# Graph sums of two message-passing stages: window sums added in SBUF by VectorE instead of stored and reloaded through DRAM

**Trace summary.** The page is one execution under the profiler, slowest core; times in us unless marked ns, Lnnn a source line. Parts: engine busy times, 40 slices in busy tenths (PEclk is TensorE's granted clock), DMA queues, the critical chain, the costliest instruction groups (busy, mean ns, idle before and its releaser), DMA issues. The chain is left out here.

```text
span 4688.2 us, 66600 instructions
## 1 busy us (share of the span) xinstructions
PE 3550.5 (76%) x20836; PEld 3053.2 (65%) x20836; DVE 1653.5 (35%) x5500; ACT 1105.6 (24%) x2321; POOL 3186.4 (68%) x3331
## 2 busy tenths in 40 slices
PE   1877777777777777777996277777877887878778
PEld 1877777777777777776885155666656666656666
DVE  6434434343434344335666122222222222222222
ACT  3111111111111111114663022222222222222222
POOL 4777777777777777761222777777777777777771
PEclk7988989899888888998998578888888888888889
DMA  6344444444444444441112544444444444444441
GB/s 187 114 122 120 122 120 119 123 120 122 120 120 119 123 120 122 120 115 54 54 47 73 157 118 127 121 129 121 123 125 124 125 123 126 121 127 121 128 122 37
DMA packets 241546, 542.24 MB, mean 116 GB/s; under 512 B 61676, under 2 KB 108990, under 8 KB 241476
## 3 DMA queue, kind: packets, MB, share of 16 engines
q0 software_dynamic: 155392, 430.52, 33.4%
q10 hardware_dynamic: 50316, 66.06, 4.2%
q1 hardware_dynamic: 35768, 44.79, 3.0%
HBM read 481.66 MB, written 59.48 MB: 115 GB/s over the span
## 5 line engine op out<-in xcount | busy, mean ns | idle before, releaser
L1691 POOL DMA_INDIRECT ring<-table,index x1616 | 1540.4, 953 | 512.8 <-issue 477.0
L696 POOL DMA_INDIRECT ring<-xn,index x1588 | 1513.8, 953 | 489.2 <-issue 477.6
L824 PE MATMUL bank<-spare,ring 128*128 128x160 f32 x6448 | 1119.1, 336 | 502.6 <-DMA ring<-xn,index 438.4
L824 PEld LDWEIGHTS bank<-spare,ring 128*128 128x128 f32 x6448 | 1042.9, 217 | 560.1 <-issue 369.9
L1886 PE MATMUL bank<-ring,acc 128*32 128x264 f32 x3232 | 333.6, 582 | 373.2 <-DMA ring<-table,index 373.2
L1760 ACT ACTIVATE ework<-bank,bn 128x256 f32<-128x256 f32 x800 | 408.4, 561 | 633.3 <-PE bank L1907 450.5
L902 DVE TENSOR_SCALAR spare<-cell,scal 128x160 f32<-128x160 f32 x1612 | 509.3, 377 | 0.0
L1886 PEld LDWEIGHTS bank<-ring,acc 128*32 128x32 f32 x3232 | 152.9, 154 | 505.0 <-issue 495.0
L1907 PE MATMUL bank<-acc,wa 128*128 (+1 forms) x1600 | 430.3, 416 | 46.7 <-ACT acc L1751 46.7
L719 ACT COPY nodes<-bank 128x256 f32<-128x256 f32 x101 | 37.6, 372 | 1692.7 <-PE bank L838 1692.7
L1907 PEld LDWEIGHTS bank<-acc,wa 128*128 128x128 f32 x1600 | 324.2, 209 | 160.8 <-issue 108.5
(11 more groups left out here) (272 smaller groups left out, 3491.0 us busy)
## 6 DMA issues: line engine op xcount, KB each, us to landing
ring<-table,index POOLq DMA_INDIRECT x1616, 2.8
ring<-xn,index POOLq DMA_INDIRECT x1612, 2.8
sums<-acc ACTq DMA_DIRECT2D x101, 132.0 KB, 2.3
sums<-nodes ACTq DMA_DIRECT2D x101, 128.0 KB
acc<-sums ACTq DMA_DIRECT2D x25, 264.0 KB, 2.9
table<-frow SPq DMA_DIRECT2D x24, 264.0 KB, 3.0
nx<-in_x ACTq DMA_DIRECT2D x24, 256.0 KB
nsums<-sums ACTq DMA_DIRECT2D x24, 256.0 KB, 2.8
```

The source lines that it names most:

```text
L696: pool.indirect_dma_start(ring[:, m * BT + t, :], None, k.xn_d, bass.IndirectOffsetOnAxis(ap=index[m][:, t:t + 1], axis=0)).then_inc(got[m ...
L824: ins = pe.matmul(win[q][:, h, :], ring[:, m * BT + q * QUAD + t, h * P:(h + 1) * P], onehot[:, (q * QUAD + t) % HELD, :], start=(t == 0), ...
L1691: pool.indirect_dma_start(ring[:, par * BT + t, :], None, k.table1_d, bass.IndirectOffsetOnAxis(ap=index[par][:, t:t + 1], axis=0)).then_i ...
```

**Old kernel.**

| stretch (us from the start) | what runs | PE busy | DVE busy | ACT busy | POOL busy |
|---|---|---|---|---|---|
| 102 to 2102 | first graph stage | 1515.47 | 815.07 | 294.86 | 1513.35 |
| 2102 to 2124 | its end | 7.93 | 5.50 | 4.06 | 0.20 |
| 2124 to 2560 | router and first experts | 402.38 | 278.87 | 243.37 | 87.00 |
| 2560 to 4594 | second graph stage with second experts | 1526.96 | 469.48 | 499.80 | 1540.41 |
| 4594 to 4626 | last window, last norm | 27.09 | 6.70 | 8.82 | 0.00 |
| 4626 to 4688 | experts of the last group | 51.69 | 13.77 | 18.54 | 0.00 |

**Task.**

```python
x = x + L0_gnn(layernorm(x))   # per edge: w_e * h[src], summed per (relation, dst);
                               # per relation a block-diagonal 256x256 product; summed over 8 relations
x = x + L0_ffn(layernorm(x))   # two of 8 experts, 256 -> 512 -> 256
x = x + L1_gnn(layernorm(x))   # p_e = exp(score); out[dst] = sum(p_e * proj[src]) / sum(p_e), 8 heads
x = x + L1_ffn(layernorm(x))   # all 8 experts, three 256x256 layers each, weighted by gates
```

**Change tried.** The sums of all nodes stay in SBUF, features on partitions and nodes on columns (`k.acc`, and `k.acc_s` for the eight denominators of the second stage), and are set to zero at the start of each graph stage. The window product is taken the other way round, so that its result has features on partitions. VectorE adds it to the columns of its nodes (`add_window`). The stores and loads of sums, the carry product and its one-hot are gone. For each group ScalarE copies the 256 columns out (`keep_columns`), TensorE turns them back into rows in PSUM (`fetch`), and VectorE's norm reads them there. To free a PSUM bank in the second stage, the second expert layer has one bank instead of two, so that each expert's second layer waits until ScalarE has read that of the expert before. Small tiles of the second stage that lay in `k.acc` get SBUF of their own.

```diff
-CARRY = BT
-SPAN = BT + 2
-JOIN = BT + 1
+SPAN = BT + 1
+JOIN = BT
...
+ACOLS = COLS + P
...
+        banks = [a.bank(f"bank0_{i}", BANK) for i in range(7)]
         win = [banks[q][:, 0:H * CELLS].rearrange("p (h c) -> p h c", h=H) for q in range(QUADS)]
-        rows_ps = banks[4][:, 0:D]
+        window_ps = banks[4][:, 0:H * P].rearrange("p (h n) -> p h n", h=H)
+        columns = sums[:].rearrange("f h (t p) -> f h t p", t=PAIR)
+        rows_ps = banks[6].rearrange("p (t d) -> p t d", t=PAIR)
         turn_ps = banks[5].rearrange("p (h t n) -> p h t n", h=H, t=PAIR)
...
-                act.copy(carry_off[:, m:m + 1], k.offs[:, cols(b, 1), CARRY])
                 act.copy(scal[m][:], k.meta[:, :, cols(b * BT, BT)]).then_inc(staged, 1)
 
-            def move_window(b, par):
-                act.wait_ge(done, b + 1)
-                if not (isinstance(b, int) and b == 0):
-                    act.wait_ge(kept, 16 * b)
-                act.copy(nodes[:, par, :], rows_ps).then_inc(moved, 1)
-
-            def keep_window(b, par):
-                _, base = nc.values_load_multi_w_load_instructions(
-                    k.base16[0:1, cols(b, 1)], engines=[act.engine], min_val=0, max_val=COLS - P,
-                    skip_runtime_bounds_check_because="edge_tables clamps every base to 0..COLS-P")
-                act.wait_ge(moved, b + 1)
-                act.dma_start(k.sums0_d[cols(base[0] + AHEAD0, P), :], nodes[:, par, :]).then_inc(kept, 16)
+            def keep_columns(j):
+                act.wait_ge(windowed, STEP0 * j + LAG)
+                if not (isinstance(j, int) and j == 0):
+                    act.wait_ge(turned, j)
+                n = tiles0(j)
+                act.copy(columns[:, :, 0:n, :], k.acc[:, :, cols(first_row(j), n * P)].rearrange(
+                    "f h (p t) -> f h t p", t=n)).then_inc(columns_kept, 1)
...
+                if on_chip and mine and p == NORM0:
+                    keep_columns(j)
                 if window:
-                    move_window(b - 1, (m - 1) % 2)
+                    act.wait_ge(done, b)
                 if gathers and later:
                     stage_index(b + 3, (m + 3) % 4)
                 if window:
                     act.copy(cells[(m - 1) % 4], zero[:].unsqueeze(1).broadcast_to([P, H * RELS, P + NEAR])
                              ).then_inc(cleared, 1)
-                    keep_window(b - 1, (m - 1) % 2)
...
             def weigh(b, m):
-                first = isinstance(b, int) and b == 0
                 pe.wait_ge(added, QUADS * b + quads_of(b))
-                if not first:
-                    pe.wait_ge(moved, b)
-                    pe.wait_ge(carried, b)
-                    pe.matmul(rows_ps, carry_hot[:, m % 2, :], nodes[:, (m - 1) % 2, :], start=True, stop=False,
-                              skip_group_check=True)
+                if not (isinstance(b, int) and b == 0):
+                    pe.wait_ge(windowed, b)
                 for h in range(H):
                     for r in range(RELS):
-                        ins = pe.matmul(rows_ps[:, h * P:(h + 1) * P], cells[m][:, h * RELS + r, 0:P],
-                                        k.wblk[:, h, r, :], start=(first and h == 0 and r == 0),
-                                        stop=(r == RELS - 1), skip_group_check=True)
+                        ins = pe.matmul(window_ps[:, h, :], k.wblk[:, h, r, :], cells[m][:, h * RELS + r, 0:P],
+                                        start=(r == 0), stop=(r == RELS - 1))
                 ins.then_inc(done, 1)
+
+            def fetch(j):
+                pe.wait_ge(columns_kept, j + 1)
+                if not (isinstance(j, int) and j == 0):
+                    pe.wait_ge(xn_made, j)
+                for t in range(tiles0(j)):
+                    for h in range(H):
+                        ins = pe.transpose(rows_ps[:, t, h * P:(h + 1) * P], columns[:, h, t, :], k.ident[:])
+                ins.then_inc(fetched, 1)
...
+                    if on_chip and mine and p == NORM0 and q == 1:
+                        fetch(j)
                     if window and q == (0 if isinstance(b, int) and b == BATCHES - 1 else 2):
                         weigh(b - 1, (m - 1) % 4)
...
-            def carry(b, m):
-                if not (isinstance(b, int) and b < 3):
-                    dve.wait_ge(done, b - 1)
-                dve.tensor_scalar(carry_hot[:, m % 2, :], k.iota[:], carry_off[:, m:m + 1], None, ALU.is_equal
-                                  ).then_inc(carried, 1)
+            def add_window(b):
+                _, base = nc.values_load_multi_w_load_instructions(
+                    k.base16[0:1, cols(b, 1)], engines=[dve.engine], min_val=0, max_val=COLS - P - AHEAD0,
+                    skip_runtime_bounds_check_because="a node's number is below N")
+                dve.wait_ge(done, b + 1)
+                if not (isinstance(b, int) and b == 0):
+                    dve.wait_ge(windowed, b)
+                here = k.acc[:, :, cols(base[0] + AHEAD0, P)]
+                dve.tensor_tensor(here, here, window_ps, ALU.add).then_inc(windowed, 1)
...
+                if on_chip:
+                    dve.wait_ge(fetched, j + 1)
+                else:
+                    dve.wait_ge(s_load, 16 * j + 16)
                 dve.wait_ge(x_load, 16 * j + 16)
-                st.then(dve.tensor_tensor(row, row, sums[:, 0:n, :], ALU.add))
+                st.then(dve.tensor_tensor(row, row, (rows_ps if on_chip else sums)[:, 0:n, :], ALU.add))
...
+                if window:
+                    add_window(b - 1)
                 if mine and p == NORM0:
-                    norm(j)
+                    norm(j, on_chip)
...
+                for h in range(H):
+                    dve.memset(k.acc[:, h, :], 0.0).then_inc(g_ready, 1)
+                dve.wait_ge(g_ready, 5 + H)
...
-        xt, xs = carve(2 * H, GCOLS), carve(H, GCOLS)
-        onehot, carry_hot, join_hot = carve(2 * BT, SLICE), carve(2, P), carve(2, P)
-        slices = carve(ROW1)
-        nodes = [carve(ROW1) for _ in range(2)]
-        xn = carve(GROUP, ROW1)
-        gate_t = carve(GROUP, P, rows=X)
+        xt, xs = a.sb("xt1", [P, 2 * H, GCOLS]), a.sb("xs1", [P, H, GCOLS])
+        onehot, join_hot = a.sb("onehot1", [P, 2 * BT, SLICE]), a.sb("join_hot1", [P, 2, P])
+        slices = a.sb("slices1", [P, ROW1])
+        xn = a.sb("xn1", [P, GROUP, ROW1])
+        columns = xn[:].rearrange("p t d -> p (t d)")[:, 0:H * GCOLS].rearrange("f (h t p) -> f h t p", h=H, t=GROUP)
+        columns_s = a.sb("columns_s1", [HEADS, GROUP, P])
+        gate_t = a.sb("gate_t1", [X, GROUP, P])
...
-        p1, p2 = ([v.rearrange("p (c n) -> p c n", c=CH) for v in banks[i:i + 2]] for i in (2, 4))
+        p1, p2 = ([banks[i].rearrange("p (c n) -> p c n", c=CH) for i in pair] for pair in ((2, 3), (4, 4)))
+        window_ps = banks[0][:, 0:(H + 1) * P].rearrange("p (h n) -> p h n", n=P)
+        rows_ps = banks[5].rearrange("p (t d) -> p t d", t=GROUP)
+        den_ps = fin_ps[:, 0:GROUP * HEADS].rearrange("p (t h) -> p t h", t=GROUP)
...
+                act.copy(slices[:], win).then_inc(sliced, 1)
+
+            def keep_columns(j):
+                act.wait_ge(windowed, STEP * j + LAG)
+                if not (isinstance(j, int) and j == 0):
+                    act.wait_ge(xn_turned, j)
+                act.copy(columns, k.acc[:, :, cols(GCOLS * j, GCOLS)].rearrange("f h (p t) -> f h t p", t=GROUP))
+                act.copy(columns_s[:], k.acc_s[:, cols(GCOLS * j, GCOLS)].rearrange("f (p t) -> f t p", t=GROUP)
+                         ).then_inc(columns_kept, 1)
...
-                        if window:
-                            act.wait_ge(kept, 16 * b)
-                        load_sums(j2)
+                        if on_chip:
+                            keep_columns(j2)
+                        else:
+                            load_sums(j2)
...
-                    pe.wait_ge(moved, b)
+                    pe.wait_ge(windowed, b)
...
             def join(b, par):
-                first = isinstance(b, int) and b == 0
                 pe.wait_ge(sliced, b + 1)
-                ins = pe.matmul(win, join_hot[:, par, :], slices, start=True, stop=first)
-                if not first:
-                    ins = pe.matmul(win, carry_hot[:, par, :], nodes[1 - par], start=False, stop=True)
-                ins.then_inc(windowed, 1)
+                for h in range(H):
+                    pe.matmul(window_ps[:, h, :], slices[:, h * P:(h + 1) * P], join_hot[:, par, :],
+                              start=True, stop=True)
+                pe.matmul(window_ps[0:HEADS, H, :], slices[:, D:ROW1], join_hot[:, par, :], start=True, stop=True
+                          ).then_inc(laid, 1)
+
+            def fetch(j):
+                pe.wait_ge(columns_kept, j + 1)
+                if not (isinstance(j, int) and j == 0):
+                    pe.wait_ge(bias_added, j)
+                for t in range(GROUP):
```

(84 more changed lines are left out.)

31 lines of the change are left out of this document (7 added, 24 removed).

**Forecast.** The prediction took GpSimd's back-to-back gathers to bound both graph stages, leaving only the two ends to change: 4681.75 - 0.8 (first stage's end) + 2 (second stage's end) = about 4683 us, range 4677 to 4691.

**Outcome.** About level: a run takes 0.18% more time than it did.

The kernel after takes 4691.42 us, the median of 35 runs, against 4682.76 us for the kernel before in 35 runs beside them: a ratio of 1.0018, 95% interval 1.0013 to 1.0023. It is 8.7 us slower.

What follows compares the result with a forecast made beforehand.

Steps and rivals of the forecast that it cites:

- Both stages are bounded by GpSimd's gathers, and nothing removed is something it waits for: Both graph stages: 1616 gathers each, about 2030 us a stage; removed store, reload, carry product and one-hot run beside them.
- The additions run beside the gathers, which take 953 ns each as before: Graph stages: one VectorE add of about half a microsecond per batch, plus transposes and copies per group, hidden beside gathers.
- The prediction's sentence on the slower side: Graph stages: adds and zeroing stretch one gather per batch by 0.15 us, 30 us over 202 batches; slower by over 0.2%: 0.11.
- The first stage is unchanged but for its end: First graph stage: the sum holds no term for it except the 0.8 us gain at its end.
- The end of the first stage gains 0.8 us: First stage's end: norm starts near 2113.9 instead of 2114.71, a gain of 0.8 us.
- The forecast mechanism: First stage's end: column copy (0.6 us) after ScalarE's clearing, four transposes (0.7 us) and hand-overs replace waiting for reloaded sums.
- The end of the second stage costs 2 us: Second stage's end: norm starts near 4623.7 instead of 4621.74, moving the turn at 4628.41 by 2 us.
- the steps forecast: Second stage's end: norm needs six transposes, about 1 us, after first-layer products ending at 4622.64; TensorE mostly waits for the turn.
- The second layer's single bank costs nothing: Second expert layer: one PSUM bank costs nothing where ScalarE reads it in 1 us between other products.

**Why the prediction was wrong.**

The prediction was 4683 us, with 4677 to 4691 us as its range and a chance of 0.82 that the time stays within 0.2%. The kernel took 4691.42 us, 8.7 us more than the kernel before beside it. That is 0.4 us above the range; the ratio of 1.0018 lies within the 0.2%, but its interval (1.0013 to 1.0023) is clear of 1. That the miss is so small is luck: a loss of 10 us that the prediction had at nothing was half made up by a gain of 5.5 us that it did not have either.

**The main cause** is a VectorE operation that the change only moved. The one-hot comparison of the second graph stage (128x512, both sources in SBUF, 0.67 us) now runs after the new window adds, 0.5 us later relative to GpSimd's gathers, which come every 1.25 us. A gather that starts while the comparison is running lasts until the comparison is over and then its own 0.95 us, less about 0.07 us: with 0.50 us of the comparison to go a gather took 0.43 us more, with 0.25 us to go 0.18 us more, and with 0.09 us to go 0.02 us more. 74 of 102 comparisons met a gather's start instead of 38, and cost 16.0 us instead of 5.3 us. GpSimd's chain of gathers is the whole length of the stage, so each of these lands in the time.

What counts is the two sources in SBUF, not the comparison: the plain 128x512 adds of the second stage's norm, with both sources in SBUF, hold gathers back in the same way (eight gathers, 3.4 us, in the kernel after), while the add of the first stage's norm, of the same size but with one source in PSUM, was running at 12 gathers' starts and held back none.

With the comparison put back in front of the adds, and all added work kept, the kernel took 4678.39 us, 13 us less (some 9 us of it beside the comparison, 3 us beside the norm's adds, which moved too). With a mere 0.4 us of delay in front of the same comparison in the kernel before, that kernel took 4696.91 us, 13 us more. With the comparison cut into 16 short ones with a per-partition scalar in both kernels, the one with the change took 4677.05 us and the one without it 4680.82 us. So the change's own work costs nothing in the graph stages that these runs can show.

**Step by step:**

- *Both stages are bounded by GpSimd's gathers, and nothing removed is something it waits for.* Right: after the change GpSimd still waits at most 0.3 us for an index, and its idle time moved by 0.2 us.
- *The additions run beside the gathers, which take 953 ns each as before.* This is the step that failed: it put the second stage's gathers at no change, and they cost 10.1 us more. It looked at what GpSimd waits for, and not at what makes a gather longer, nor at what the adds move. The prediction's sentence on the slower side did name stretched gathers, but blamed the adds and the zeroing (30 us, 4712 us). Neither stretches any: 19 of 101 window adds of the second stage were running at a gather's start, and the only gather among them that grew (start 4058.26) also met the comparison, which ran since 4058.21; beside the zeroing, 5.5 us a piece, the gathers took 0.94 to 0.95 us. What stretches them has both sources in SBUF, and it could be seen in the kernel before: its gathers took 953 ns on average, but nine in ten of them 940 to 950 ns.
- *The first stage is unchanged but for its end* (so the sum has it). Wrong in the kernel's favour. Its norm now reads the sums from PSUM. With both sources in SBUF 16 of 25 adds met a gather's start and cost 4.0 us; with one in PSUM 12 of 25 did and cost nothing. The excess of the stage (what its gathers ran over their undisturbed spacing, added up) fell from 9.9 to 4.5 us, 5.5 us by sums taken before rounding; the other 1.5 us lie beside one-hots of 128x160. Every profile of a kernel with the change and the norm reading PSUM has this gain. That the source of the add makes the difference is read from the traces: the one run that aimed at it, with the sums copied to SBUF first, also moved the adds off the gathers' starts and decides nothing.
- *The end of the first stage gains 0.8 us.* It gained nothing: 25.15 and 25.18 us from the last gather to the router. The forecast mechanism worked: the norm started sooner after the last window product (3.49 us after its end instead of 4.94 us). But the last sixteen matmuls before it took 4.09 us instead of 2.41 us. They followed idle time of 2.42 us in the one and 2.40 us in the other, but the granted clock was 0.79 in the stretch 2092 to 2100, a mix of the levels of 1.2 and 2.4 GHz, where the kernel before had 1.00 in the stretch 2098 to 2106, 2.4 GHz throughout. Why the clock differed is open, and it is not of the change alone: these matmuls took 4.0 to 4.1 us in three of four profiles with the change and in one of four without it.
- *The end of the second stage costs 2 us.* Right, and by the steps forecast: from the last slice products to the turn of the last group it took 31.58 us instead of 29.50 us. TensorE then waited 3.08 us for that turn instead of 2.32 us, and the 10 us from there on ran at a granted clock of 0.66 instead of 0.83, that is longer at 1.2 GHz; there two groups of eight matmuls took 3.78 and 3.10 us instead of 3.38 and 2.23 us, 1.3 us more in all. Against that the last gather's rows landed 1.1 us sooner after its issue. From last gather to end: +2.3 us, and it repeats: 97.1 to 98.2 us in the four profiles with the change, 94.3 to 95.7 us in the four without it.
- *The second layer's single bank costs nothing.* Nothing in the traces speaks against it; it was not tested alone.

The sum that the traces give in place of the forecast is +10.1 us for the second stage's gathers, -5.5 us for the first stage's, and +2.3 us for the end: +7.0 us before rounding, against 8.7 us measured (interval of the ratio: 6 to 11 us). The rest of 1.7 us is not assigned; it is less than the excess of the same kernel differs between two profiles (10.1 and 12.5 us in the second stage of the kernel before).

The Trainium skill's page "SBUF — State Buffer", section "Who interferes with whom", states the rule: VectorE and GpSimd share one pair of SBUF ports, and a VectorE instruction with two SBUF inputs contends with a GpSimd instruction that reads SBUF, while one with at most one SBUF input outside the 2-port modes does not. By that rule the trace agrees: the two-source comparison held gathers back by its remaining time less 0.07 us, the window add with one source in PSUM by nothing; and the gather's row names `index`, a tile in SBUF, among what it reads. The same section infers that such a two-source operation does not stall DMAs that GpSimd issues, as making descriptors needs the write side. Here the measurement decides otherwise: an indirect gather was held back up to 0.5 us by a `tensor_tensor`. Why its start is what a comparison can hold back, no run shows.

**What to carry to other kernels.**

Where GpSimd's indirect gathers are the bound, VectorE's operations with two SBUF sources (comparisons against a broadcast tile, adds of two SBUF tiles) lengthen the critical path whenever one of them is running at a gather's start, although no semaphore says so: list them, and for each the gathers that start within it. Split such an operation into short ones with a per-partition scalar: that took 14 us off the changed kernel though VectorE spends 184 us more. Or give it one source in PSUM, which by the traces costs a gather nothing, though no run tested that alone. And when a change puts even half a microsecond in front of such an operation, look at where it now falls relative to the gathers; the effect can be larger than that of all the work that the change adds or removes.

**What the runs showed of the hardware that had not been expected.**

- Only the start of a gather is exposed. A two-source operation that began and ended within a gather's 0.95 us left it at 0.94 to 0.95 us.
- Operations of one SBUF tensor and a per-partition scalar do little: a 128x128 one had 0.14 us of excess in all over the 8 times when it was running at a gather's start. The 128x160 ones of the first stage, 0.3 us each and four in a row, held back 80 gathers by 0.05 us on average. The memset of 128x6528 f32 (5.5 us) did nothing to the four or five gathers that started during each.
- The same kernel before took 4683.93 us on one chip and 4697.50 us on another, and the spacing of undisturbed gathers differs too, 1.2502 against 1.2532 us, which over 3200 gathers is 10 of the 14 us. (On the first chip the spacing was read from variants of the kernel, 1.2497 to 1.2502 us.)
